# Context stores in two copies, and transpositions and projections of the next K and Q one step earlier in a fused cross-attention kernel

**Profiler page.** One profiled execution on the slowest core, in us unless ns is written; L12 is line 12 of the kernel. 1 busy time (PEld: TensorE's weight loads), 2 busy tenths in 40 slices (PEclk: granted clock), 3 DMA queues, 4 the chain that ended last, 5 costly groups with the idle time before them and its releaser, 6 DMA issues.

```text
span 1354.4 us, 26047 instructions
## 1 busy us (share of the span) xinstructions
PE 1204.9 (89%) x6656; PEld 648.0 (48%) x6656; DVE 936.1 (69%) x1870; ACT 846.5 (62%) x1574; POOL 559.9 (41%) x644
## 2 busy tenths in 40 slices
PE   4698988999898989898989898999898885999998
PEld 3353444444443444444444444444443334788887
DVE  6677777777767776777777776777776744566664
ACT  3176757666666666666666675767675665566764
POOL 4353637273626272727272635464523023112221
PEclk9698999999989898999899998999898997999999
DMA  4717474756565656564747565656555622212221
GB/s 140 141 37 118 100 150 104 134 123 116 130 105 126 109 124 111 123 114 121 114 122 117 126 114 132 105 137 101 125 98 109 124 75 72 94 62 93 81 74 63
DMA packets 75409, 147.76 MB, mean 109 GB/s; under 512 B 15985, under 2 KB 19569, under 8 KB 73329
## 3 DMA queue, kind: packets, MB, share of 16 engines
q1 hardware_dynamic: 70080, 145.27, 51.1%
q10 hardware_dynamic: 5296, 2.11, 0.6%
HBM read 53.49 MB, written 42.47 MB: 71 GB/s over the span
## 4 chain that ended last, share of the span: by engine, by line
PE 60%; DMA 15%; ACT 8%; SPq 7%; DVE 4%; issue 4%; ACTq 2%; POOL 0%; POOLq 0%; DVEq 0%
PE pv_ps L1061 14%; PE a_bank L1050 8%; PE a_bank L999 7%; DMA stacks<-m_both 7%; SPq L341 6%; ACT probs L657 6%; PE d_bank L1040 5%; DMA stacks<-parts 5%; PE d_bank L1027 5%; PE a_bank L1118 4%; PE a_bank L1007 3%; PE pv_ps L1139 2%; PE d_bank L1139 2%; PE a_bank L1123 2%; DVE neg_max L782 1%
## 5 line engine op out<-in xcount | busy, mean ns | idle before, releaser
L782 DVE TENSOR_REDUCE neg_max<-d_bank 128x1 f32<-128x512 f32 x1024 | 652.1, 683 | 222.0 <-PE d_bank L1040 219.0
L657 ACT ACTIVATE probs<-a_bank 128x512 f32<-128x512 f32 x1024 | 546.1, 608 | 258.8 <-PE a_bank L1050 221.8
L1040 PE MATMUL d_bank<-stacks 48*128 48x512 f32 x1024 | 395.9, 488 | 55.3 <-DMA stacks<-parts 50.1
L1050 PE MATMUL a_bank<-stacks 50*128 50x512 f32 x1024 | 377.4, 459 | 17.8 <-DMA stacks<-m_both 15.7
L1061 PE MATMUL pv_ps<-probs,v_ones 128*32 128x512 f32 x2048 | 291.6, 643 | 35.6 <-ACT probs L657 35.6
L1050 PEld LDWEIGHTS a_bank<-stacks 50*128 50x128 f32 x1024 | 173.5, 196 | 210.0 <-ACT probs L657 103.1
L1040 PEld LDWEIGHTS d_bank<-stacks 48*128 48x128 f32 x1024 | 176.2, 198 | 90.3 <-issue 49.5
L504 POOL CAST ln_parts_k<-ln_k 128x512 fp32r<-128x512 f32 x30 | 18.4, 613 | 281.0 <-ACT ln_k L632 230.1
L1061 PEld LDWEIGHTS pv_ps<-probs,v_ones 128*32 128x32 f32 x2048 | 41.3, 110 | 130.5 <-ACT probs L657 83.8
L717 ACT ACTIVATE stacks<-a_bank,b_col 128x512 fp32r<-128x512 f32 x64 | 44.2, 691 | 70.0 <-PE a_bank L1123 69.6
L1118 PE MATMUL a_bank<-stacks,w_parts 128*128 128x512 f32 x256 | 72.4, 405 | 2.1 <-ACT stacks L705 2.1
(11 more groups left out here) (111 smaller groups left out, 1598.8 us busy)
## 6 DMA issues: line engine op xcount, KB each, us to landing
stacks<-parts SPq DMA_DIRECT2D x384, 128.0 KB, 4.7
ctx_scratch<-pv_sb SPq DMA_DIRECT2D x64, 256.0 KB
kv_in<-in_ctx_dram SPq DMA_DIRECT2D x16, 512.0 KB, 5.0
x_in<-in_x_dram SPq DMA_DIRECT2D x16, 512.0 KB, 5.2
q_scratch<-ln_q SPq DMA_DIRECT2D x16, 512.0 KB, 5.1
ctx_raw<-ctx_scratch SPq DMA_DIRECT2D x32, 256.0 KB
inv_sum<-inv_scratch SPq DMA_DIRECT2D x32, 256.0 KB
q_res<-q_scratch SPq DMA_DIRECT2D x16, 512.0 KB, 5.9
```

The source lines that it names most:

```text
L657: act.activation(probs[:, s % 2, j, :], a_tile("sc", b, s, j)[:, :], ACT.Exp, scale=SCALE).then_inc(a_taken, 1)
L782: dve.tensor_reduce(neg_max[:, g % 2, column(j ^ 1, c):column(j ^ 1, c) + 1], d_tile("mx", b, q, j)[:, :], AX_X, ALU.max, negate=True).the ...
L1040: pe.matmul(ps[:, :], q_rows[:, c * P:(c + 1) * P], k_rows, start=True, stop=True).then_inc(d_made, 1)
L1050: pe.matmul(ps[:, :], k_rows[:, c * P:(c + 1) * P], q_rows, start=True, stop=True).then_inc(a_made, 1)
```

**Old kernel.**

| | before |
|---|---|
| time, median of 3 runs | 1361.21 us (1361.17 to 1367.91) |
| profiled execution | 1356.2 us, span 1354.4 us |
| PE busy | 1204.9 us (89%) |
| DVE / ACT / POOL busy | 936.1 / 846.5 / 559.9 us |
| mean granted TensorE clock | 0.933 |
| granted clock in the first two of 40 slices, in tenths | 9, 6 |
| stacks<-parts copies | x384, 128.0 KB each, median 4.7 us to landing |
| ctx_scratch<-pv_sb stores | x64, 256.0 KB each |

**Task.**

```python
q = layer_norm(transpose(x + pos));  kv = layer_norm(transpose(ctx + pos))
Q, K, V = split(q @ Wq), split(kv @ Wk), split(kv @ Wv)
attn = einsum('bhqd,bhkd->bhqk', Q, K) / sqrt(16)
ctx = einsum('bhqk,bhkd->bhqd', softmax(attn), V)
r = ctx @ Wo + q
out = transpose(gelu(layer_norm(r) @ W1 + b1) @ W2 + b2 + r)
```

**Change tried.** Four of the table's kinds of work move: t_out of the next K goes from step 1 to step 0, t_out of the next Q to slots 1 and 3 of step 1; the four projections go from (3,1), (3,3), (4,2), (5,1) to (2,2), (3,1), (3,3), (4,2), with Q's first half ahead of K's second; one of the two v tiles of step 0 goes to the end of the batch before. The split does the remainder of K before the rounding of Q. Each context store becomes two copies, one for each half of the partitions, and the waits count both.

```diff
-    A_AT = {(0, 2): [("v", 0, 2), ("v", 0, 3)],
-            (1, 1): [("t_out", 1, "k", 0), ("t_out", 1, "k", 1)],
-            (1, 3): [("t_out", 1, "q", 0), ("t_out", 1, "q", 1)],
-            (3, 1): [("proj", 1, "k", 0)], (3, 3): [("proj", 1, "k", 1)],
-            (4, 2): [("proj", 1, "q", 0)], (5, 1): [("proj", 1, "q", 1)],
+    A_AT = {(0, 2): [("v", 0, 3), ("t_out", 1, "k", 0), ("t_out", 1, "k", 1)],
+            (1, 1): [("t_out", 1, "q", 0)], (1, 3): [("t_out", 1, "q", 1)],
+            (2, 2): [("proj", 1, "k", 0)], (3, 1): [("proj", 1, "q", 0)],
+            (3, 3): [("proj", 1, "k", 1)], (4, 2): [("proj", 1, "q", 1)],
...
-            (13, 3): [("v", 1, 0)], (15, 3): [("v", 1, 1)]}
+            (13, 3): [("v", 1, 0)], (14, 2): [("v", 1, 1)], (15, 3): [("v", 1, 2)]}
...
-    A_START += [("v", 0, c) for c in range(2)]
+    A_START += [("v", 0, c) for c in range(3)]
...
-                    sp.dma_start(ctx_dram[b].rearrange("(t g u) r n -> g t (u r) n", t=CT, g=NG)[g],
-                                 pv_sb[:, g % 2, :]).then_inc(pv_stored[g], DMA)
+                    for t in range(CT):
+                        first = t * HPT + g * CT
+                        sp.dma_start(ctx_dram[b, first:first + CT].rearrange("u r n -> (u r) n"),
+                                     pv_sb[t * HALF:(t + 1) * HALF, g % 2, :]).then_inc(pv_stored[g], DMA)
...
                         for n in "kq":
                             wait_apart(pool, a_taken, a_upto("proj", b, n, t))
                             pool.tensor_copy(hi[n][:, t, :], full[n][:, t, :]).then_inc(kq_hi[n], 1)
-                        for n in "kq":
                             wait_apart(pool, kq_hi[n], b * CT + t + 1)
                             pool.tensor_tensor(lo[n][:, t, :], full[n][:, t, :], hi[n][:, t, :].bitcast(F32),
                                                ALU.subtract).then_inc(kq_lo[n], 1)
```

More of the change, by code:

```diff
@@ L346, in store_pv @@
                     wait_apart(sp, pv_taken, b * NG + g + 1)
-                    sp.dma_start(ctx_dram[b].rearrange("(t g u) r n -> g t (u r) n", t=CT, g=NG)[g],
-                                 pv_sb[:, g % 2, :]).then_inc(pv_stored[g], DMA)
+                    for t in range(CT):
+                        first = t * HPT + g * CT
+                        sp.dma_start(ctx_dram[b, first:first + CT].rearrange("u r n -> (u r) n"),
+                                     pv_sb[t * HALF:(t + 1) * HALF, g % 2, :]).then_inc(pv_stored[g], DMA)
                 def load_ctx(b):
                     for g in range(NG):
-                        wait_apart(sp, pv_stored[g], (b + 1) * DMA)
+                        wait_apart(sp, pv_stored[g], (b + 1) * CT * DMA)
                     sp.dma_start(sums[:, :], ctx_dram[b, :, D, :].rearrange("h (a n) -> h a n", a=P // H)
@@ L669, in take_pv @@
                     if g >= 2:
-                        act.wait_ge(pv_stored[g - 2], (b + 1) * DMA)
+                        act.wait_ge(pv_stored[g - 2], (b + 1) * CT * DMA)
                     elif not zero(b):
-                        act.wait_ge(pv_stored[g + 2], b * DMA)
+                        act.wait_ge(pv_stored[g + 2], b * CT * DMA)
                     act.activation(pv_sb[:, g % 2, :], pv_ps[:, :], ACT.Copy).then_inc(pv_taken, 1)
```

**After the run.** New time over old: 0.9322, so faster.

The changed kernel takes 1267.57 us (median of four runs, 1266.47 to 1268.12), the kernel before 1361.19 us in the same comparison: a ratio of 0.9322, 95% interval 0.9253 to 0.9391, or some 94 us less. The profiled execution took 1268.0 us, its span is 1266.2 us.

What follows compares the result with a forecast made beforehand. TensorE was taken to set the pace, stopping once per batch at step 9. Fifteen batches times (2.2 us of stop + 5 us of clock), about 108 us, less some 15 us, gave 1268 us, range 1240 to 1325.

Steps and rivals of the forecast that it cites:

- Step that failed: Context stores on the sync queue: they gain little and only leave the queue sooner or later; second store adds 0.64 us.
- The step before it: Stack copies on the sync queue begin about 3 us earlier, so the stop shrinks from 2.7 to about 0.5 us.
- The stop: TensorE at step 9 waits for the next batch's stacks, about 2.7 us per batch; forecast to shrink to about 0.5.
- The reason given: Split on GpSimd ends about 4 us earlier; then the sync queue decides, so stack copies begin about 3 us earlier.
- The premise for that: TensorE waits of up to 1.0 us for the placed maxima left the clock at 1.00, so it should stay up.
- The clock's term: After each step 9 stop, about 10 us per batch at half clock, where 5 would do: 5 us gained per batch.
- The sum: Whole kernel: 15 batches times (2.2 + 5) us, about 108 us, less some 15 us; 1268 us predicted.
- The 15 us taken off: Deduction from the 108 us for batches where the stop stays long or another wait takes its place.
- The rival: At step 9 the queue's inverse and stores hold the copies, so the stop stays: about 1371 us; slower given 0.06.

**Why the prediction was right, and which step failed.**

The prediction was 1268 us and the measured time 1267.57 us, but steps on the way there failed, and that their errors cancelled to within 1 us is luck.

**Main cause, shown.** The whole gain of 94 us needs both halves of the change. With the store put back to one copy, the moves and the new order of the split alone gave 1356.12 us (ratio 0.9967, interval across 1). The kernel before with only the stores in two copies took 1322.06 us (0.9686). Both together took 1267.57 us (0.9322). What TensorE waits for at the next batch's first stack is the landing of the six stack copies, less the time by which they start ahead of it. In one batch of each kernel:

| | copies start ahead of TensorE's need | first issue to use | stop |
|---|---|---|---|
| before | 6.9 us | 10.1 us | 3.2 us |
| moves and order, store in one copy | 9.7 us | 11.8 us | 2.2 us |
| stores in two copies only | 6.9 us | 9.3 us | 2.3 us |
| both | 9.1 us | 9.3 us | 0.3 us |

The moves bring the earlier start, the stores the shorter landing. Stops of 2.2 us and more are followed by the half clock in the steady batches of the first three kernels; with both changes the clock stays at 1.00 from 400 to 900 us.

The landing depends on the store that stands just ahead of the copies. A store of the old shape is read back only 9.4 us after its issue, one of the new shape after 4.2 us. A copy of the old shape leaves two small packets and one of the new shape sixteen, while the number of larger packets is the same; that this means two DMA engines against sixteen is a reading of these counts. When the single store was put behind the stack copies instead, their stop went, and the load of the Q residual behind the store took 11.2 us instead of 6.8, with a new stop of up to 4.1 us; that kernel took 1364.59 us.

**Step that failed.** "The stores themselves gain little; they only leave the queue sooner or later." Alone they gained 38 us. Only their issue time, one more of 0.64 us, was priced; the shape of the copy, whose slowest dimension was 2, was not. With each store of the changed kernel cut into two copies by columns, so that the 2 stays, it took 1379.68 us: a second copy as such is not what helps, though the rows of those copies are also half as long. The step before it, that an earlier start of the copies carries over in full to their landing, failed with it: with the moves alone the copies began 2.8 us earlier and their landing took 1.7 us longer.

**The stop.** Forecast from 2.7 to 0.5 us per batch; measured 0.3 us in the steady batches, 37 us fewer waits for the stacks in the run. The reason given, that the queue and no longer the split decides when the copies begin, is what the trace after shows: the split ends at 585.05, the second store's issue at 586.45, the copies begin at 586.84 us. The waits of 0.2 to 0.4 us left the clock at 1.00, as forecast. The premise for that, that waits of up to 1.0 us leave it there, does not hold everywhere: with extra matmuls filling the stop of the kernel before, three waits of 0.9, 1.1 and 1.5 us for VectorE were followed by 0.50.

**The clock's term was too large.** Ten microseconds per batch at half clock were counted as 5 us lost, 75 us in all. Half-clock time did fall from 181 to 56 us, which bounds the gain at some 63 us. For the same 6656 matmuls TensorE was busy 1165.1 us instead of 1204.9, so the clock gave some 40 us, 2.7 us per batch and not 5. Keeping TensorE busy in the stop of the kernel before cut half-clock time by 80 us, at most 40 us of gain, and the kernel became 19 us faster. Part of the rest is that the faster TensorE waits for VectorE, 8 us more there; the filled stop, 3.3 us in the batch read, was not shorter either.

**Term that was missing.** The waits for the placed maxima fell by 11 us, and the stores alone did that (4.3 us in that run). The prediction used these waits only to argue about the clock. In the profiled execution with only the stores changed, the waits for placed maxima, stacks and context fell by 11, 5 and 5 us and TensorE's busy time by 9 us, which makes up that run's shorter span.

**The sum.** Between the two profiled executions, 88 us apart in span, the waits for stacks, placed maxima, context and probabilities changed by -37, -11, -4 and +6 us and TensorE's busy time by -40 us, 86 us together. So the clock's term was 35 us too high. The 15 us taken off, the maxima left out and the stop's somewhat larger gain made up for most of it. The 15 us were meant for batches in which the stop stays or another wait takes its place; of that the trace after shows 6 us more for the probabilities.

**The rival.** The stop was to stay because the queue's inverse and stores hold the copies, at 1371 us. They do hold the copies in the changed kernel, yet the stop went. Where the store was left in one copy the stop did stay, through the landing and not through an issue of 0.64 us.

**Open.** Which of the moves counts beside the new stores is not shown, as no run has the new stores with only the order of the split or only the moved projections.

**What to carry to other kernels.**

Before a transfer's start is moved forward on a queue, look at what stands just ahead of it: here a slow store took back 1.7 of the 2.8 us that the earlier start had won. Read a copy's access pattern for its slowest dimension, and count the small packets per copy (two against sixteen here) as a sign of how far it is spread. The Trainium skill, DMA: Bandwidth & Descriptors, section "Rules for kernel authors", advises against two transfers to disjoint partition halves, since both run over all engines; here the whole store left only two small packets, and the two halves made the kernel 38 us faster by themselves, so in this case the measurement decides.

**What the runs showed of the hardware.**

A store that leaves only two small packets, read as one for each DMA engine that it uses, holds up later copies of the same queue: a load of 512 KB issued behind it took a median of 11.2 us, and 6.8 us when the store stood ahead of the six stack copies. Issuing six stack copies right behind it took 8.2 us, and 5.7 us behind a store in two copies of sixteen small packets each. Stops of TensorE of 2.2 to 3.2 us were followed by the clock at 0.50 in the steady batches of the kernel before and of either half of the change alone, while the waits of up to 0.4 us after the change were not. In between, the length of the wait does not decide alone: waits of up to 1.1 us for the placed maxima left the clock at 1.00 in the kernel before; where the stop was filled with matmuls, three of four waits of 0.9 to 1.5 us for VectorE were followed by 0.50. Filling the stop kept the clock up in most batches (mean 0.962 instead of 0.933) and gave back only 19 us.
